# An AdaLN block with attention and experts on one core: the tail reordered, and h added on VectorE

### What does this kernel compute?

```
h = _layernorm(x) * (1 + ca) + sa
x = x + ga * attention_stack(h)          # L = 4 layers, ends in _ln(x, gf, bef)
h = _layernorm(x) * (1 + cb) + sb
# the experts' part, with E = 16, K = 2, F = 176
logits = h @ router_w + router_b
vals, idx = top_k(softmax(logits), K)
expert_inputs = zeros(E, C, d).at[idx, pos].add(h where pos < C)
expert_outputs = silu(e_in @ w_gate) * (e_in @ w_up) @ w_down
x = x + gb * (h + silu(h @ sw_gate) * (h @ sw_up) @ sw_down
                + weighted sum of the two expert outputs)
```

### Which lines change?

It moves calls within the tail programs of the four engines and within GpSimd's drain. The shift of rows 5 to 7's norms is computed on VectorE by one instruction (`dve_shift`) in place of two on GpSimd; row 7's norms are applied by ScalarE and two VectorE operations of a whole row in place of VectorE alone. The centred values stand in PSUM bank 7, and the last step's scaled values in SBUF in place of bank 7. In `shared_down` the product of h with the identity is gone; `shared_add`, called within experts 0 to 7, adds h from `Hr`.

```diff
--- before.py
+++ after.py
@@ -267,7 +267,7 @@
-        F_BY_ACT, G_BY_ACT = (0, 1, 2, 3, 5, 6), (0, 1, 2, 5, 6)
+        F_BY_ACT, G_BY_ACT = (0, 1, 2, 3, 5, 6, 7), (0, 1, 2, 5, 6, 7)
...
@@ -562,12 +562,22 @@
-            return ps[:, 7 if b == B - 1 else 2, :].rearrange("p (n d) -> p n d", n=NT)
+            return ps[:, 7, :].rearrange("p (n d) -> p n d", n=NT)
+
+        def dve_shift(dve, b, name, mean_var, small):
+            dve.wait_ge(q[name + "_rstd"], b + 1)
+            dve.scalar_tensor_tensor(out=small[:, 3, :], in0=mean_var[:, :, 0], scalar=-1.0, in1=small[:, 2, :], op0=ALU.mult,
+                                     op1=ALU.mult).then_inc(q[name + "_shift"], 1)
...
@@ -612,14 +622,14 @@
-            if b in F_BY_ACT:
+            if b in F_BY_ACT and b <= LOOP_ROWS:
                 pool_shift(pool, b, "f", f_mean_var[:, b % 2], f_small[:, b % 2], turns(F_BY_ACT, b))
...
@@ -801,17 +811,19 @@
 
         def pool_tail(pool):
 
-            def scatter_row(first_one, last_one):
+            def scatters(first_one, last_one):
                 for n in range(first_one, last_one):
                     pool_scatter(pool, n // 2, n % 2)
 
             late = 2 * LOOP_ROWS * NT
+            scatters(late, late + 2)
+            pool_g_root(pool, 5)
+            scatters(late + 2, late + 4)
+            pool_g_root(pool, 6)
             pool_f_root(pool, 7)
-            scatter_row(late, late + 3)
-            pool_g_root(pool, 6)
-            scatter_row(late + 3, late + 5)
+            scatters(late + 4, late + 9)
             pool_g_root(pool, 7)
-            scatter_row(late + 5, 2 * TILES)
+            scatters(late + 9, 2 * TILES)
 
             for e in range(E):
                 par = e % 2
@@ -842,30 +854,35 @@
                 wait(pe, q["shd_sb"], r)
                 for n in range(NT):
                     o = ps[:, 4, n * P:(n + 1) * P]
-                    pe.matmul(o, hT_all[:, (r * NT + n) * P:(r * NT + n + 1) * P], ident[:, :], start=True, stop=False)
-                    pe.matmul(o, hid_a[:, n * P:(n + 1) * P], swd[:, 0, :], start=False, stop=False)
+                    pe.matmul(o, hid_a[:, n * P:(n + 1) * P], swd[:, 0, :], start=True, stop=False)
                     mm = pe.matmul(o, hid_b[:, n * P:(n + 1) * P], swd[:, 1, :], start=False, stop=True)
                 mm.then_inc(q["shd_ps"], 1)
 
             pe.wait_ge(gelu_done, TILES * L)
             pe_turn(pe, 3, ps[:, 3, :])
             pe_logits(pe, 3)
+            pe.wait_ge(y2_done, TILES * L)
+            shared(0)
             pe_turn(pe, 4, ps[:, 3, :])
             pe_logits(pe, 4)
-            pe.wait_ge(y2_done, TILES * L)
+            shared(1)
             pe_counts(pe, 1)
+            shared_down(0)
+            shared(2)
+            shared_down(1)
             pe_turn(pe, 5, ps[:, 3, :])
             pe_logits(pe, 5)
             pe_turn(pe, 6, ps[:, 3, :])
             pe_logits(pe, 6)
-            shared(0)
+            shared(3)
+            shared_down(2)
             pe_counts(pe, 2)
             pe_turn(pe, 7, ps[:, 3, :])
             pe_logits(pe, 7)
-            shared(1)
-            shared_down(0)
+            shared(4)
             pe_counts(pe, 3)
-            for r in range(2, B):
+            shared_down(3)
+            for r in range(5, B):
                 shared(r)
                 shared_down(r - 1)
             shared_down(B - 1)
@@ -921,21 +938,29 @@
                 act.activation(hT_all[:, r * S:(r + 1) * S], ps[:, 4, :], ACT.Copy).then_inc(q["shd_sb"], 1)
 
             act_turned(act, 3, ps[:, 3, :])
+            shared_gates(0)
+            act_turned(act, 4, ps[:, 3, :])
             act_f_norm(act, 5)
-            act_turned(act, 4, ps[:, 3, :])
             act_route(act, 1)
+            act_f_norm(act, 6)
+            shared_gates(1)
+            shared_kept(0)
+            shared_gates(2)
             act_g_norm(act, 5)
-            act_f_norm(act, 6)
+            shared_kept(1)
             act_turned(act, 5, ps[:, 3, :])
             act_g_norm(act, 6)
+            act_f_norm(act, 7)
             act_turned(act, 6, ps[:, 3, :])
             act_route(act, 2)
-            shared_gates(0)
+            act_g_norm(act, 7)
+            shared_gates(3)
+            shared_kept(2)
             act_turned(act, 7, ps[:, 3, :])
-            shared_gates(1)
             act_route(act, 3)
-            shared_kept(0)
-            for r in range(2, B):
+            shared_gates(4)
+            shared_kept(3)
+            for r in range(5, B):
                 shared_gates(r)
                 shared_kept(r - 1)
             shared_kept(B - 1)
@@ -983,52 +1008,62 @@
                 dve.wait_ge(q["ua_ps"], r + 1)
                 dve.tensor_tensor(hid_a[:, :], sil_a[:, :], ps[:, 2, :], ALU.mult).then_inc(q["eha_done"], 1)
 
+            dve_f_shift(dve, 5)
+            dve_f_statistics(dve, 6)
             f_mult(dve, 5)
-            f_add(dve, 5)
-            dve_g_statistics(dve, 5)
-            dve_f_statistics(dve, 6)
             dve_logits_shift(dve, 3, 5)
+            dve_f_shift(dve, 6)
+            shared_hidden(0)
             dve_route_choose(dve, 1, 0)
-            dve_f_statistics(dve, 7)
             dve_route_choose(dve, 1, 1)
             dve_route_weights(dve, 1)
-            g_mult(dve, 5)
+            f_add(dve, 5)
             dve_route_pick(dve, 1)
             dve_route_place(dve, 1)
+            dve_g_statistics(dve, 5)
+            shared_hidden(1)
+            f_mult(dve, 6)
+            f_add(dve, 6)
+            dve_g_statistics(dve, 6)
+            dve_f_statistics(dve, 7)
+            dve_g_shift(dve, 5)
+            shared_hidden(2)
+            dve_g_shift(dve, 6)
+            dve_f_shift(dve, 7)
+            g_mult(dve, 5)
             g_add(dve, 5)
-            f_mult(dve, 6)
-            dve_f_centre(dve, 7)
-            f_add(dve, 6)
-            dve_f_finish(dve, 7)
-            dve_g_statistics(dve, 6)
+            g_mult(dve, 6)
+            g_add(dve, 6)
+            f_mult(dve, 7)
+            f_add(dve, 7)
             dve_g_statistics(dve, 7)
-            g_mult(dve, 6)
-            dve_g_centre(dve, 7)
-            g_add(dve, 6)
-            dve_g_finish(dve, 7)
             dve_logits_shift(dve, 5, 7)
+            dve_g_shift(dve, 7)
             dve_route_choose(dve, 2, 0)
             dve_route_choose(dve, 2, 1)
             dve_route_weights(dve, 2)
+            g_mult(dve, 7)
+            g_add(dve, 7)
             dve_route_pick(dve, 2)
             dve_route_place(dve, 2)
-            shared_hidden(0)
+            shared_hidden(3)
             dve_logits_shift(dve, 7, 8)
-            shared_hidden(1)
             dve_route_choose(dve, 3, 0)
             dve_route_choose(dve, 3, 1)
             dve_route_weights(dve, 3)
             dve_route_pick(dve, 3)
             dve_route_place(dve, 3)
-            for r in range(2, B):
+            for r in range(4, B):
                 shared_hidden(r)
 
             def shared_add(r):
                 dve.wait_ge(q["shd_sb"], r + 1)
                 wait(dve, q["xsh_done"], r)
                 dve.tensor_tensor(ysh[:, :, :], hT_all[:, r * S:(r + 1) * S].rearrange("p (n d) -> p n d", n=NT),
-                                  wide(mod[:, r:r + 1, 5, :]), ALU.mult).then_inc(q["ysh_done"], 1)
-                dve.wait_ge(q["ysh_done"], r + 1)
+                                  Hr[:, tile_rows(r), :], ALU.add).then_inc(q["ysh_done"], 1)
+                dve.wait_ge(q["ysh_done"], 2 * r + 1)
+                dve.tensor_tensor(ysh[:, :, :], ysh[:, :, :], wide(mod[:, r:r + 1, 5, :]), ALU.mult).then_inc(q["ysh_done"], 1)
+                dve.wait_ge(q["ysh_done"], 2 * r + 2)
                 dve.tensor_tensor(X[:, tile_rows(r), :], X[:, tile_rows(r), :], ysh[:, :, :], ALU.add).then_inc(q["xsh_done"], 1)
 
 
@@ -1323,7 +1358,6 @@
                 wait(pool, xg1_done, tiles - 2)
                 pool.tensor_tensor(X[:, at:at + 2, :], xg1[:, :, :], gains[:, 1, layer:layer + 1, :].to_broadcast([P, 2, D]), ALU.add
                                    ).then_inc(x1_ready, 2)
-                scatter_next(2)
                 root2(last - 2, mv2, var2[:, :], rstd2[:, :])
                 shift_2(last - 2, mv2)
                 wait(pool, mv1_done, tiles)
@@ -1335,13 +1369,13 @@
                 root2(last - 1, last_mean_var, var2[:, :], rstd2[:, :])
                 shift_2(last - 1, last_mean_var)
                 pool_f_root(pool, 4)
+                scale_2(last - 1)
                 root2(last, z_mean_var, z_small[:, 0, :], z_small[:, 2, :])
                 pool_g_root(pool, 4)
-                scale_2(last - 1)
+                pool_f_root(pool, 5)
+                scatter_next(1)
+                pool_f_root(pool, 6)
                 scatter_next(2 * LOOP_ROWS * NT - scattered[0])
-                pool_f_root(pool, 5)
-                pool_g_root(pool, 5)
-                pool_f_root(pool, 6)
 
```

(16 more changed lines are left out.)

### What does the profiler show before the change?

One profiled execution on the slowest core, in us unless ns is written; L12 is line 12 of the kernel. 1 busy time (PEld: TensorE's weight loads), 2 busy tenths in 40 slices (PEclk: granted clock), 3 DMA queues, 4 the chain that ended last, 5 costly groups with the idle time before them and its releaser, 6 DMA issues. The chain is left out here.

```text
span 1095.1 us, 18589 instructions
## 1 busy us (share of the span) xinstructions
PE 928.4 (85%) x4818; PEld 662.2 (60%) x4818; DVE 833.0 (76%) x2380; ACT 565.1 (52%) x1416; POOL 767.1 (70%) x980
## 2 busy tenths in 40 slices
PE   1677999999999999999989999989979158899970
PEld 0344667666676766666666777666656135677750
DVE  3688888888888888889989888988868573266435
ACT  2335556666656666666667666646544223233320
POOL 3477877776776776777889867768886567157770
PEclk9989999999999999999999999999999558999995
DMA  9993000000000000000000000000000001144439
GB/s 239 271 222 36 1 1 1 2 1 1 1 1 2 1 1 1 1 1 1 1 1 1 1 2 1 1 6 11 12 10 13 12 30 54 40 123 143 138 96 237
DMA packets 67344, 47.15 MB, mean 43 GB/s; under 512 B 22386, under 2 KB 58658, under 8 KB 67114
## 3 DMA queue, kind: packets, MB, share of 16 engines
q1 hardware_dynamic: 52792, 32.77, 12.8%
q0 software_dynamic: 4608, 9.51, 2.6%
q10 hardware_dynamic: 9842, 3.69, 1.4%
HBM read 24.71 MB, written 21.23 MB: 42 GB/s over the span
## 5 line engine op out<-in xcount | busy, mean ns | idle before, releaser
L1210 POOL TENSOR_TENSOR kv<-qk,v 128x1024 f32<-128x1024 f32 x128 | 252.2, 1971 | 4.6 <-DVE qk L1775 4.3
L1382 PE MATMUL ps<-kv,tri 128*128 128x384 f32 (+1 forms) x768 | 247.2, 459 | 0.0
L1781 DVE TENSOR_TENSOR prod<-ps,qk 128x1152 f32<-128x1152 f32 x128 | 173.1, 1353 | 55.5 <-PE ps L1382 55.5
L1382 PEld LDWEIGHTS ps<-kv,tri 128*128 128x128 f32 x768 | 139.5, 195 | 70.3 <-issue 4.7
L1789 DVE TENSOR_REDUCE red<-prod 128x144 f32<-128x1152 f32 x128 | 173.2, 1353 | 4.4
L1431 PE MATMUL ps<-x1T,w 128*128 128x512 f32 x240 | 125.9, 606 | 4.0 <-ACT hT L1614 0.6
L1420 PEld LDWEIGHTS ps<-w,hT 128*128 128x128 f32 x960 | 113.9, 195 | 11.1 <-issue 11.1
L1420 PE MATMUL ps<-w,hT 128*128 128x128 f32 x960 | 118.8, 278 | 0.0
L821 POOL DMA_INDIRECT expert_out_scratch<-kv,dest_u x80 | 77.8, 973 | 54.5 <-DVE kv L1041 32.5
L1585 ACT ACTIVATE rl<-ps 128x256 f32<-128x256 f32 x128 | 48.6, 380 | 123.3 <-PE ps L1370 122.8
L1370 PE MATMUL ps<-wqkv,xT 128*128 128x384 f32 x256 | 108.3, 506 | 0.0
(11 more groups left out here) (265 smaller groups left out, 2133.9 us busy)
## 6 DMA issues: line engine op xcount, KB each, us to landing
kv<-expert_in_scratch SPq DMA_DIRECT2D x16, 330.0 KB, 3.0
expert_in_scratch<-room SPq DMA_DIRECT2D x16, 325.0 KB, 11.7
expert_out_scratch<-room SPq DMA_DIRECT2D x4, 1024.0 KB, 10.9
mod<-mod_scratch SPq DMA_DIRECT2D x1, 2304.0 KB, 9.1
x_wide<-in_L_attn_x_dram SPq DMA_DIRECT2D x8, 256.0 KB, 6.4
ewg<-in_L_ffn_w_gate_dram SPq DMA_DIRECT2D x16, 88.0 KB
expert_out_scratch<-kv,dest_u POOLq DMA_INDIRECT x80
w<-in_L_attn_W_dram SPq DMA_DIRECT2D x1, 1024.0 KB, 9.0
```

The source lines that it names most:

```text
L1210: pool.tensor_tensor(kv[:, n, 0:HD * D].rearrange("p (e h d) -> p e h d", e=HD, h=H), qk[:, n, 1, :].rearrange("p (h d) -> p h d", h=H).un ...
L1382: mm = pe.matmul(ps_cum[:, j, 0:columns], tri[:, :], kv[:, n, j * CB:j * CB + columns], start=True, stop=True)
L1781: dve.tensor_tensor(prod[:, :].rearrange("p (b e c) -> p b e c", b=3, e=3), ps_cum.rearrange("p b (e c) -> p b e c", e=3), qk[:, n, 0, :]. ...
```

### How long did it take before?

| | before |
|---|---|
| median of 3 runs | 1095.9 us (1095.67 to 1096.03) |
| profiled execution | 1096.96 us, span 1095.1 us |
| TensorE products busy | 928.4 us, 85% of the span |
| VectorE busy | 833.0 us, 76% |
| GpSimd busy | 767.1 us, 70% |
| ScalarE busy | 565.1 us, 52% |

### What was predicted before the run?

The prediction took TensorE's shared products to bound the experts' start, 12 us behind the scatters. It summed 1095.9 - 15.5 (earlier start) + 2.5 (low clock) to about 1083 us, range 1077 to 1091 eight times in ten.

### What happened to the run time?

The edit saved 1.7% of the run time.

The changed kernel takes 1076.85 us (median of 4, 1076.23 to 1078.17) where the kernel before took 1095.97: ratio 0.9826, 95% interval 0.9809 to 0.9843, 19.1 us less. The profiled execution has a span of 1075.2 us, 19.9 less.

What follows compares the result with a forecast made beforehand.

Steps and rivals of the forecast that it cites:

- the earlier start of the experts: First expert's transposes: expected near 939 us instead of 954.8, 15.5 us earlier.
- What bounds the kernel before: Start of the experts: TensorE's shared products bound it at 954.81 us, 12 us after the scatters would allow (about 943).
- The identity products: TensorE's shared rows: 32 products removed, 7.1 us in all; with rows moved, done near 925 us, scatters then setting the start.
- the first scatter addresses: VectorE's scatter addresses of rows 3 and 4, before GpSimd's late scatters: expected at about 873 us instead of 880.52.
- Scatters from first to last: GpSimd's scatters of the last five rows: 55.6 us plus about 3 us for two roots and a wait; last near 932.
- From the last scatter to the first expert: Landing and load before the experts: last scatter issued near 932 us, experts starting near 939.
- The restart at a low clock: TensorE at the start of the experts: 2.5 us given back for restarting at a low clock after its wait.
- VectorE's eight additions: Within the experts: eight added additions of 0.7 us, counted as nothing because VectorE has idle time in each expert.
- The feared stop of GpSimd: Slower case: VectorE's shared products delay addresses of rows 5 to 7, GpSimd stands over 15 us; near 1099 us; slower 0.04.

### Why was the prediction right or wrong?

The direction and the mechanism held; the size did not: 1083 us was predicted, 1077 to 1091 as the range, and 1076.85 us measured, 6 us below the prediction and just outside. The term that was mis-sized is the earlier start of the experts: 15.5 us forecast, 21.7 measured.

**What bounds the kernel before.** The prediction said that TensorE, busy with the shared rows until 954.8 us, starts the experts 12 us later than the scatters would let it. Right: with only the identity products removed the scatters ended at the same time (936.6 us) and the experts started 6.6 us earlier, 6.1 us of the time.

**The main cause.** The experts start 21.7 us earlier, at 933.1 us instead of 954.8, and the new orders do it (with the shifts on VectorE and row 7's norms by ScalarE, which no run took out): with the 32 identity products back on TensorE the first expert began at 932.9 us and the kernel took 0.9834 of the time before, against 0.9826 and 0.9831 for the whole change. Two chains had to be shortened together, TensorE's shared rows and GpSimd's scatters. With the shared rows put back behind the routes the scatters still ended at 927 us, but TensorE started the experts only at 945.1, and the kernel took 1093.5 us. With GpSimd's roots of rows 5 and 6 put back behind seven scatters of rows 0 to 2, the last scatter was issued at 935.6 us instead of 927.9 (936.5 in the kernel before), the experts started at 941.1, and the kernel took 1093.3 us. So the place of these roots is nearly all of what the scatters gained.

**The identity products.** The prediction counted 7.1 us less work on TensorE, said that with the shared rows moved it would be done near 925 us, and that the scatters would then set the start. All three hold (TensorE's last shared product stands at 924.1), so the removal of these products, worth 6.1 us by itself, adds nothing measurable to the new order.

**The step that failed, the first scatter addresses.** The addresses of rows 3 and 4, which release the first of the 40 late scatters, were put at about 873 us; they came at 868.8, and the first late scatter at 869.2, 3.8 us before the forecast. That is the largest part of the miss: of the 5.9 us by which the experts started ahead of the 939 forecast, 3.8 are this, 0.3 the scatters and 1.8 the way from the last scatter to the first expert. VectorE had stood idle for 10.45 us before row 5's product, since row 5's root came behind the scatters of rows 0 to 2; taking up this wait was seen, but counted as 7.5 us of gain, with no reason given for less than the wait itself, where 11.8 were measured. ScalarE's norm of row 5 ran at 857.2 us, right behind row 4's copy, instead of 865.7; and the drain itself came out 1 us shorter, since two scatters no longer stood before its roots (VectorE waited 0.86 us instead of 1.74 for one of them, and row 4's h was ready at 854.85 instead of 855.80).

**Scatters from first to last.** Forecast 59 us, measured 58.7, with 2.3 us of waiting for row 7's norm, the longest wait within them. Right.

**From the last scatter to the first expert.** Forecast 7 us, measured 5.2 (2.31 landing, 2.67 load, the rest issue): 1.8 us too much. The prediction had the duration of the load from a row and only a guess for the landing. A slip goes the same way: 954.8 less 939 is 15.8 us, and the sum used 15.5.

**The restart at a low clock.** Forecast 2.5 us back; measured 2.1 in the first expert, where the granted clock was 0.64 after a wait of 8.55 us. Right within 0.4 us. In all, the part behind the start grew by 1.8 us, from 140.3 to 142.1.

**VectorE's eight additions, counted as nothing.** The traces agree, as far as they go: with the additions the part behind the start took 142.1 us, without them, with the same low clock, 142.9. The kernel before with only the products removed had 141.9 against 140.3, so up to 1.6 us is possible there; 1.1 of it is TensorE waiting for the experts' loads (1.7 against 0.6 us), and whether the additions cause that was not isolated.

**The feared stop of GpSimd** for over 15 us behind the routes of rows 5 to 7 did not come; between the late scatters its longest wait was the 2.3 us.

**Late loads, for which the prediction had no term,** did not touch the changed kernel: TensorE waited 0.7 us in all for the loads of the later experts, 0.6 in the kernel before. But they appear when a part of the order is put back. On one chip the roots of rows 5 and 6 behind the scatters cost 15.7 us for a start 9.6 us later, with 8.8 us of such waits against 1.0; with the shared rows behind the routes the waits were 9.6 us. In all three of these traces each late load had an instruction packet begin 2.0 to 3.0 us behind its issue. What stays open is why the packets fall at this offset in those orders and hardly in the changed one: the engines' programs behind the start are the same in all of them, and no run moved the packets alone.

### What carries over to other kernels?

When several chains of work meet at a barrier (here the start of the experts), write down when each would be done alone; a cut in one is worth only its lead over the next, and cuts in different chains don't add up: here 6.1 us alone, next to nothing on top of 19. A serial stream of small operations (40 scatters at 1.26 us apart) is best shortened at its first one: what delays the first address is then worth its full length (7.0 us at the first scatter, 7.7 at the last). And fill an engine's waiting time with later work from the same engine even where that work is in no hurry, as long as it is done before the barrier.

### What did the runs show of the hardware?

- Late loads went together with instruction packets on a DMA queue. In the two runs with the roots of rows 5 and 6 behind the scatters, ten loads of 330 KB had one that began 2.0 to 2.8 us after their issue, and landed after 4.3 to 5.1 us; the eighteen others behind the first two of each run landed within 3.2 us. The next transposes wait for that load. In the first of these runs the load after a late one was issued 7.9 to 8.3 us after it, where others followed at about 6.5 us. That the packet is the cause was not tested by a run of its own; the two fell together in all ten, and in five more with the shared rows behind the routes (2.0 to 3.0 us behind the issue; 5.2 us where a landing is recorded), but in the changed kernel's two traces a load with a packet 2.4 us behind its issue landed after 2.6 and 2.8 us. The Trainium skill, "Runtime: NRT & Kernel Launch", Instruction fetch mechanics, says that an engine's sequencer fetches its next instructions in blocks of 16 KiB over a DMA queue of its own, mostly hidden. The packet of 0.02 MB agrees with the size; hidden it may be from the engine that fetches, but these landings suggest that a load beside it can feel it.
- TensorE was back at half clock after a wait of 5.76 us as after one of 8.55 us (granted clock 0.50 and 0.51 over the first 5.5 us; five transposes in 1.30 us both times, 0.77 at full clock), so shortening that wait by 2.8 us gave nothing back.
- A partial kernel can scatter far more than the kernels at either end: 1086.4 to 1096.9 us over ten executions with the late roots, 1076.2 to 1078.2 over four of the whole change.
